# Row maxima one unit earlier, values products issued in pairs, and a rearranged preparation in an attention and mixture kernel

## The diff under test

In the preparation the units go by halves of the tokens (x, then v, for the first half, then for the second); VectorE takes the low half of the v weights over from GpSimd, computes the heads' coefficients after the first low parts of x, and takes the units in another order; GpSimd fills the second q_stack ahead of the first two experts' splits; ScalarE's splits come later, and the q and k products wait for each half of their weights by itself. SyncE waits for the high parts apart from the low ones and issues two of the three first spread loads (cwb) after those of k_stack. The row maxima of the first group start at unit 2 of the mixture instead of unit 3, and are spread over the units up to the same last one. In the attention the values products are issued after the scores of every even unit, for the two units before it; what follows them (evacuation, normalisation, turning, placing) comes one unit later, and the pieces of the projection are shifted by a unit. The diff, cut to these parts:

```diff
@@ -103,8 +103,8 @@
     return n // NATT * sum(map(len, ENTRY_HEADS)) + sum(map(len, ENTRY_HEADS[:n % NATT]))
 
 
-PIECES = [[(0, 0), (0, 1)], [(0, 2)], [(1, 0)], [(1, 1)], [(1, 2), (2, 0)], [(2, 1)], [(2, 2)],
-          [(0, 3), (1, 3)], [(3, 0)], [(3, 1)], [(3, 2)], []]
+PIECES = [[(0, 0), (0, 1)], [(0, 2)], [(1, 0)], [(1, 1)], [(1, 2), (2, 0)], [(2, 1)], [],
+          [(2, 2)], [(0, 3), (1, 3)], [(3, 0)], [(3, 1)], [(3, 2)]]
 
 
 def half_of(n):
...
@@ -141,7 +141,7 @@
 MAX_COST = [64 + len(u[5]) * u[3] for u in MAXU]
 
 
-MIX_FIRST = 3
+MIX_FIRST = 2
 TAIL = 3
 MIX_MAX = [range(0)] * MIX_FIRST + spread(MAX_COST, [1] * (len(MIXU) - TAIL - MIX_FIRST))
 ATT_SLOTS = [u[3] + 128 for u in ATTU]
...
@@ -293,17 +293,19 @@
         out_six = sem("out_six")
 
 
-        PREP = [("x", c, hf) for hf in range(2) for c in range(CC)] + [("v", t) for t in range(TT)] \
+        PREP = [u for hf in range(2) for u in [("x", c, hf) for c in range(CC)] + [("v", 4 * hf + t) for t in range(4)]] \
             + [("qk", b, hf) for b in (0, 1, 2) for hf in range(2)] + [("cw", hf) for hf in range(2)] \
             + [("qk", 3, hf) for hf in range(2)]
         unit = {u: i for i, u in enumerate(PREP)}
         LAST_X, LAST_V = unit[("x", CC - 1, 1)], unit[("v", TT - 1)]
-        FIRST_SPLITS = (("v", 5), ("v", 7))
-        ROUTE_AT = [unit[("qk", 0, 0)], unit[("qk", 0, 1)], unit[("qk", 1, 0)]]
+        FIRST_SPLITS = (("v", 7), ("qk", 0, 0))
+        ROUTE_AT = [unit[("qk", 0, 0)], unit[("qk", 0, 1)]]
+
+        LOW_ORDER = sorted((u for u in PREP if u[0] != "cw"), key=lambda u: u[0] != "x")
 
         def lows(i):
 
-            return sum(u[0] != "cw" for u in PREP[:i + 1])
+            return LOW_ORDER.index(PREP[i]) + 1
 
         block = ctx.enter_context(nc.Block())
 
...
@@ -372,17 +374,24 @@
                 sp.dma_start(cwb[f % 3][:, :], src.partition_broadcast(P)).then_inc(cwb_in[f % 3], 16)
 
             sp.wait_ge(stack_set, 2)
-            sp.wait_ge(prep_lo, lows(unit[("qk", 1, 1)]))
-            for i in range(3):
+            sp.wait_ge(prep_hi, unit[("qk", 1, 1)] + 1)
+            for i in (0, 1):
                 for r in range(2):
                     load_q(0, i, r)
+            sp.wait_ge(prep_lo, lows(unit[("qk", 1, 1)]))
+            for r in range(2):
+                load_q(0, 2, r)
             sp.wait_ge(cw_out, 16)
-            for f in range(3):
-                spread_weight(f)
-            sp.wait_ge(prep_lo, lows(unit[("qk", 3, 1)]))
-            for i in range(3):
+            spread_weight(0)
+            sp.wait_ge(prep_hi, unit[("qk", 3, 1)] + 1)
+            for i in (0, 2):
                 for r in range(2):
                     load_k(0, i, r)
+            sp.wait_ge(prep_lo, lows(unit[("qk", 3, 1)]))
+            for r in range(2):
+                load_k(0, 1, r)
+            for f in (1, 2):
+                spread_weight(f)
             for f in range(3, len(MIXU)):
                 spread_weight(f)
                 if f == 3:
...
@@ -431,8 +440,6 @@
             pool.wait_ge(few_in, 16)
             pool.tensor_tensor(wvr_raw[:, :, C:C + E], wvr_raw[:, :, C:C + E],
                                few[:, 2 * H:].unsqueeze(2).broadcast_to([P, CC, E]), ALU.mult).then_inc(wv_set, 1)
-            pool.wait_ge(wv_hi, 1)
-            pool.tensor_tensor(wT[1][:, :, 2 * C:], wvr_raw[:, :, :], wT[0][:, :, 2 * C:], ALU.subtract).then_inc(wv_lo, 1)
 
 
             def spread_heads(v, n):
...
@@ -447,8 +454,8 @@
             made = [act_t[c][:, :].rearrange("p (k h r d) -> p k h r d", k=2, h=H, r=2) for c in range(CC)]
             for c in range(CC):
                 pool.tensor_tensor(made[c][:, :, :, 0, :], std_part[c], spread_heads(k_std, 2), ALU.mult)
+                pool.wait_ge(xn_done, TT)
                 pool.tensor_tensor(made[c][:, :, :, 1, :], low_part[c], spread_heads(k_low[:, :], 2), ALU.mult)
-                pool.wait_ge(xn_done, TT)
                 for kind in range(2):
                     ins = pool.tensor_tensor(swapped[:, c, kind], low_part[c][:, 1 - kind],
                                              k_swap[:, :].unsqueeze(2).broadcast_to([P, H, R]), ALU.mult)
...
@@ -465,10 +472,10 @@
                 pool.tensor_tensor(egu[e % 2][1][:, :], eraw[:, e % 4, 0:2 * C], egu[e % 2][0][:, :], ALU.subtract)
                 pool.tensor_tensor(edn[e % 3][1][:, :], eraw[:, e % 4, 2 * C:3 * C], edn[e % 3][0][:, :],
                                    ALU.subtract).then_inc(ew_lo, 1)
+            for k in range(4):
+                pool.memset(qst[1][:, k, :].bitcast(F32), 0.0)
             split_expert(0)
             split_expert(1)
-            for k in range(4):
-                pool.memset(qst[1][:, k, :].bitcast(F32), 0.0)
             ones_stack(1)
             for c in range(2):
                 pool.wait_ge(pj_hi, c + 1)
...
@@ -557,8 +564,6 @@
             nc.scalar.activation(root[:, 0:4], veps[:, 0:4], ACT.Sqrt).then_inc(root_done, 1)
             act.wait_ge(wv_set, 1)
             nc.scalar.activation(wT[0][:, :, 2 * C:], wvr_raw[:, :, :], ACT.Copy).then_inc(wv_hi, 1)
-            act.wait_ge(var_done, 2)
-            nc.scalar.activation(root[:, 4:8], veps[:, 4:8], ACT.Sqrt).then_inc(root_done, 1)
 
             def split_expert(e):
 
...
@@ -576,8 +581,8 @@
                 if i == LAST_X + 1:
                     act.wait_ge(rvar_done, 1)
                     nc.scalar.activation(rroot[:, :], rveps[:, :], ACT.Sqrt).then_inc(rroot_done, 1)
-                if u in (("v", 0), ("v", 3)):
-                    c = u[1] // 3
+                if u in (("v", 4), ("v", 6)):
+                    c = u[1] // 2 - 2
                     act.wait_ge(weff_done, c + 1)
                     nc.scalar.activation(wT[0][:, c, 0:2 * C], act_t[c][:, :], ACT.Copy).then_inc(wqk_hi, 1)
                 act.wait_ge(prep_mm, i + 1)
...
@@ -594,6 +599,9 @@
                     for src, dst in prep_views(u, b):
                         ins = nc.scalar.activation(dst[0], src, ACT.Copy)
                     ins.then_inc(prep_hi, 1)
+                if u == ("x", CC - 1, 0):
+                    act.wait_ge(var_done, 2)
+                    nc.scalar.activation(root[:, 4:8], veps[:, 4:8], ACT.Sqrt).then_inc(root_done, 1)
                 if u in FIRST_SPLITS:
                     split_expert(FIRST_SPLITS.index(u))
                 if u in (("qk", 1, 0), ("qk", 1, 1)):
...
@@ -765,30 +773,32 @@
             measure(2)
             deviations(0)
             norm(range(TT // 2))
-            weigh()
             chain(measure(3))
             gather(1)
-            deviations(1)
-            norm(range(TT // 2, TT))
-
-            for i, u in enumerate(PREP):
+            dve.wait_ge(wv_hi, 1)
+            nc.vector.tensor_tensor(wT[1][:, :, 2 * C:], wvr_raw[:, :, :], wT[0][:, :, 2 * C:], ALU.subtract).then_inc(wv_lo, 1)
+
+            for u in LOW_ORDER:
+                i = unit[u]
                 b = bank[i % 8]
-                if u[0] == "cw":
-                    continue
                 if u == ("x", 0, 1):
                     router_square()
                 if u == ("v", 0):
+                    router_rms()
+                if u == ("v", 6):
                     dve.wait_ge(consts, 3)
                     nc.vector.tensor_reduce(top_half[:, :], identf[:, :].rearrange("p (h d) -> p h d", h=GH)[:, :, 0:HD],
                                             mybir.AxisListType.XY, ALU.add).then_inc(top_set, 1)
-                    router_rms()
-                if u in (("v", 1), ("v", 5)):
-                    c = u[1] // 4
+                if u in (("v", 4), ("v", 7)):
+                    c = u[1] // 7
                     dve.wait_ge(wqk_hi, c + 1)
                     nc.vector.tensor_tensor(wT[1][:, c, 0:2 * C], act_t[c][:, :], wT[0][:, c, 0:2 * C],
                                             ALU.subtract).then_inc(wqk_lo, 1)
                 if u[0] == "v" and u[1] % 2 == 0:
                     continue
+                if i == ROUTE_AT[0]:
+                    dve.wait_ge(prep_lo, lows(LAST_V))
+                    route_first()
                 dve.wait_ge(prep_hi, i + 1)
                 if u[0] == "v":
                     t = u[1] - 1
...
@@ -798,12 +808,13 @@
                 for src, dst in prep_views(u, b):
                     ins = nc.vector.tensor_tensor(dst[1], src, dst[0], ALU.subtract)
                 ins.then_inc(prep_lo, 1)
+                if u == ("x", CC - 1, 0):
+                    weigh()
+                    deviations(1)
+                    norm(range(TT // 2, TT))
                 if i == ROUTE_AT[0]:
-                    dve.wait_ge(prep_lo, lows(LAST_V))
-                    route_first()
+                    route_second()
                 if i == ROUTE_AT[1]:
-                    route_second()
-                if i == ROUTE_AT[2]:
                     route_third()
 
             def mix_gate(f):
...
@@ -642,8 +650,8 @@
```

(43 more changed lines are left out.)

## The computation

```python
def attention(xn, W_attn, W_proj, w_std, w_rec):
    fused = einsum('btc,fc->btf', xn, W_attn)          # Q_std, K_std, V, Q_low, K_low
    Qf_low = where(w_rec > 0.1, wr * K_low, ws * Q_low)  # ws, wr: roots of the weights of each head
    Kf_low = where(w_rec > 0.1, wr * Q_low, ws * K_low)
    Qf = concatenate([ws * Q_std, Qf_low], -1)
    Kf = concatenate([ws * K_std, Kf_low], -1)
    return einsum('btc,oc->bto', heads_joined(softmax(causal(Qf @ Kf.T / sqrt(16))) @ V), W_proj)

def mixture(xn, router_w, norm_w, gate_w, up_w, down_w):
    logits = (norm_w * xn * rsqrt(mean(xn * xn) + 1e-6)) @ router_w.T
    topw, topi = top_k(softmax(logits), 2)
    cw = zeros.at[tokens, topi].add(topw / sum(topw))
    a = silu(einsum('td,edf->tef', xn, gate_w)) * einsum('td,edf->tef', xn, up_w)
    return einsum('ted,te->td', einsum('tef,efd->ted', a, down_w), cw) * 4

xn = layernorm(x)
out = x + attention(xn, ...) + mixture(xn, ...)
```

## Baseline

| what | value |
|---|---|
| time, median of 3 (lowest to highest) | 249.54 us (249.46 to 249.88) |
| the profiled execution, its span | 249.83 us, 248.1 us |
| busy: TensorE, VectorE, GpSimd, ScalarE | 232.7, 177.5, 123.4, 118.0 us |
| chain that ended last: TensorE, VectorE, GpSimd, ScalarE | 54%, 19%, 7%, 6% |
| granted TensorE clock, 10 to 20 us and 20 to 240 us | 0.83, 1.00 |
| transfers, 40 to 50 us | engines' share 0.99, 266 GB/s |
| transfers of q_stack, k_stack, cwb | 128, 128, 256 KB each |

### Its profile

The page is one execution under the profiler, slowest core; times in us unless marked ns, Lnnn a source line. Parts: engine busy times, 40 slices in busy tenths (PEclk is TensorE's granted clock), DMA queues, the critical chain, the costliest instruction groups (busy, mean ns, idle before and its releaser), DMA issues.

```text
span 248.1 us, 4021 instructions
## 1 busy us (share of the span) xinstructions
PE 232.7 (94%) x1355; PEld 157.3 (63%) x1355; DVE 177.5 (72%) x514; ACT 118.0 (48%) x240; POOL 123.4 (50%) x173
## 2 busy tenths in 40 slices
PE   7769999999999999999999999999999999999993
PEld 2339877778888788788745555545554453666542
DVE  2996674587888768988679998899988995117033
ACT  2137853321202212000566666666666578785830
POOL 8168981876898947746142701537005370263100
PEclk9979999999999999999999999999999999999999
DMA  6913039997750799500000003950000000000102
GB/s 187 413 50 159 3 63 208 269 188 128 141 155 4 124 134 141 145 14 0 3 1 0 0 8 46 148 69 1 7 3 0 0 3 7 0 3 24 61 3 86
DMA packets 6990, 18.59 MB, mean 75 GB/s; under 512 B 1708, under 2 KB 2220, under 8 KB 6068
## 3 DMA queue, kind: packets, MB, share of 16 engines
q1 hardware_dynamic: 6376, 17.60, 32.3%
q10 hardware_dynamic: 592, 0.71, 0.9%
HBM read 10.77 MB, written 1.08 MB: 48 GB/s over the span
## 4 chain that ended last, share of the span: by engine, by line
PE 54%; DVE 19%; POOL 7%; ACT 6%; issue 5%; DMA 4%; SPq 4%; DVEq 0%; ACTq 0%
PE banks L1149 12%; PE banks L1078 11%; PE banks L1132 10%; PE banks L1053 9%; DVE banks L844 5%; PE banks L1093 5%; DVE mx L839 4%; ACT prob L642 3%; PE banks L1168 3%; DMA k_stack<-kT_hi 2%; DMA xs<-in_x 2%; PE banks L1035 2%; SPq L334 2%; ACT act_t L620 1%; POOL q_stack L471 1%
## 5 line engine op out<-in xcount | busy, mean ns | idle before, releaser
L642 ACT ACTIVATE prob<-banks 128x512 f32<-128x512 f32 (+2 forms) x160 | 76.9, 560 | 31.0 <-PE banks L1132 30.7
L1053 PE MATMUL banks<-k_stack,q_stack 128*128 128x512 f32 (+3 forms) x192 | 62.3, 355 | 2.0 <-DVE mx L839 1.2
L844 DVE CUSTOM_DVE_ANT_0 banks<-banks,mask_w 128x128 f32<-128x128 f32 (+3 forms) x128 | 59.5, 513 | 4.2 <-PE banks L1053 3.7
L504 POOL TENSOR_SCALAR_AFFINE_SELECT prob<-prob 128x256 f32<-128x256 f32 x64 | 25.3, 406 | 71.5 <-ACT prob L642 70.9
L1132 PE MATMUL banks<-q_stack,k_stack 128*128 128x512 f32 (+2 forms) x160 | 58.5, 404 | 0.0
L1132 PEld LDWEIGHTS banks<-q_stack,k_stack 128*128 128x128 f32 x160 | 28.6, 188 | 31.2 <-ACT prob L642 22.5
L839 DVE TENSOR_REDUCE mx<-banks 128x1 f32<-128x512 f32 x64 | 41.3, 683 | 5.5 <-PE banks L1053 5.4
L1149 PE MATMUL banks<-prob,v_aug 128*32 128x512 f32 (+3 forms) x384 | 40.9, 497 | 1.5 <-ACT prob L642 1.1
L1053 PEld LDWEIGHTS banks<-k_stack,q_stack 128*128 128x128 f32 x192 | 34.8, 188 | 10.8 <-DVE mx L844 3.4
L620 ACT ACTIVATE act_t<-banks 128x512 f32<-128x512 f32 x16 | 9.6, 598 | 46.4 <-PE banks L1078 46.3
L487 POOL TENSOR_TENSOR act_lo<-act_t,act_hi 128x512 fp32r<-128x512 f32 x15 | 19.4, 1291 | 15.6 <-DVE act_hi L827 15.6
(11 more groups left out here) (156 smaller groups left out, 337.3 us busy)
## 6 DMA issues: line engine op xcount, KB each, us to landing
cwb<-cw_scratch SPq DMA_DIRECT2D x16, 256.0 KB, 4.8
eraw<-in_w_exp SPq DMA_DIRECT2D x4, 768.0 KB, 7.5
q_stack<-qT_hi SPq DMA_DIRECT2D x16, 128.0 KB, 4.6
k_stack<-kT_hi SPq DMA_DIRECT2D x16, 128.0 KB, 4.9
xs<-in_x SPq DMA_DIRECT2D x1, 1024.0 KB, 4.9
q_stack<-qT_lo SPq DMA_DIRECT2D x8, 128.0 KB, 4.5
k_stack<-kT_lo SPq DMA_DIRECT2D x8, 128.0 KB, 5.6
xs<-in_x SPq DMA_DIRECT2D x3, 256.0 KB, 5.0
```

What stands on the lines that cost most here:

```text
L504: pool.affine_select(out=part, in_=part, compare_op=ALU.is_ge, fill=0.0, base=0, pattern=[[0, 2], [1, P]], channel_multiplier=-1).then_inc ...
L642: nc.scalar.activation(prob[n % 3][:, heads[0]:heads[-1] + 1, 0:w], STB[s % 4][:, 0:len(heads) * w].rearrange("p (h q) -> p h q", h=len(he ...
L844: ins = nc.vector.tensor_tensor_reduce(src, src, mask_w[:, HALF - w:HALF], 1.0, MASKED, ALU.add, ALU.max, mx[g % 2][:, piece, slot(hh), qt ...
L1053: ins = nc.tensor.matmul(max_bank(g, i)[:, j * wc:(j + 1) * wc], qst[g % 3][:, slot(hh), qt * P:(qt + 1) * P], kst[g % 3][:, hh // 2, k0:k ...
```

## On the chip

Change in run time: +2.0%.

The changed kernel takes 254.57 us (254.06 to 255.32) where the kernel before takes 249.50 (four executions of each): the ratio is 1.0204, with a 95% interval of 1.0175 to 1.0232. It is 5 us slower, outside the forecast range of 244.5 to 252.0 us. The profiled execution has a span of 252.9 us, 4.8 more than before.

A forecast was written before the change was run, and what follows sets the result against it. The prediction took the first row maxima's start in the mixture and TensorE's changes between scores and values in the attention as deciding: 249.5 + 2 - 3.5 = 248.0 us, range 244.5 to 252.0.

The forecast's parts named there:

- fewer maxima per unit: Mixture: spreading the first group's row maxima over more units gives back perhaps 1 us.
- The net cost in the mixture: Mixture: 3 us for resuming late in unit 2, less perhaps 1 us given back; net +2 us.
- the gain of the paired values products: Attention: one change between scores and values fewer in two units, up to about 6 us, taken as -3.5 us.
- The wait: Mixture unit 2: TensorE wants k_stack some 5 us before it lands; cost put at 4.6 - 1.6 = 3 us.
- The landing: Mixture: with two spread loads behind k_stack, TensorE resumes near 47 instead of 48.6 us, 1.6 us sooner.
- its case for a slower outcome: Unit 2's wait costs 4.6 us, idling lowers the clock, VectorE swallows the pairing's gain: about 252 us; slower 0.34.
- What the preparation gains vanishes in the wait: Ahead of mixture unit 2: whatever time the preparation saves is lost waiting for k_stack; no separate size given.
- the price of a change of kind on TensorE: Attention: changing between scores and values costs about 0.3 us per unit; 24 pairs save up to about 6 us.
- the cover for ScalarE: Attention: four score banks leave ScalarE just enough work to cover two values blocks; no separate size given.
- how little of the gain VectorE lets through: Attention: VectorE is busy 24.40 of 27.00 us in three of four groups, so only part arrives: 3.5 us.

## Looking back

### Why the prediction was wrong

**Outcome.** The kernel became 5 us slower (249.5 to 254.57 us), where 1.5 us faster was forecast. Main cause: the maxima moved to unit 2 want k_stack at 42.3 us, and it lands at 48.84. TensorE stands for 6.60 us and then runs at half its clock for some five microseconds more. Units 2 and 3 together take 19.49 us instead of 11.17: 8.3 us more; the wait is 6.6 of it and the slower products 1.9 (nine in 3.95 us, at full clock 2.08), and the rest of the two units is 0.2 us shorter. The shorter preparation gives 1.7 us back, units 4 to 15 give 0.8, and the attention 1.0. What is left is the 4.8 us by which the span grew. That the 0.8 come from fewer maxima per unit, as the prediction had it, is not shown: two kernels that are alike in these units differ by as much (66.99 and 67.84 us).

Two terms of the forecast's sum failed. The net cost in the mixture was put at 2 us and was 5.8; the gain of the paired values products was put at 3.5 us and was about 1. With these two the sum is 249.5 + 5.8 - 1.0 = 254.3 us.

**The wait was foreseen, its size was not.** The prediction saw that unit 2 would want the stack some 5 us before it landed, and it had the mechanism right. Two things made the wait dearer than it was priced.

- The landing. It was taken at 47 us, on the ground that two spread loads of 256 KB would go out behind k_stack. It was 48.84. GpSimd's fill ended 1.2 us later than before (35.07), which the prediction had only put as "no sooner". It looked to the wait for the normalised tiles, but that one was no longer than before (1.71 against 1.91 us); GpSimd now stood 4.15 us for the heads' coefficients, which VectorE computes later in the changed kernel. SyncE's issues follow the fill one by one, 13 of them from 35.08 to 43.7. So the last load went out only 0.29 us sooner than before (42.97 against 43.26), and it then took 5.87 us instead of 5.34, with three spread loads issued right behind it.
- The clock. The forecast's sum had no term for it; only its case for a slower outcome named it. The granted clock was 0.50 from 49 to 54 us, behind 6.60 idle microseconds. With matmuls of no use inside the wait it stayed at 1.00, the nine products took 2.12 us instead of 3.95, and the kernel took 252.81 us: about 1.8 us of the loss were the clock's, not the wait's. The Trainium skill, "TensorE: Matmul & The Clock Gate", section "What's actually happening", says that the array's clock is gated down to 1.2 GHz after idling. The trace agrees, with the granted clock of 0.50, which is that level.

**k_stack was not the only late transfer, as the prediction took it to be.** With the maxima back at unit 3, and all else as changed, the kernel still took 252.16 us. There the first spread weight reaches GpSimd at 44.09 us, after 42.32 before, and holds up unit 2's up product for 3.32 us, with a granted clock of 0.61 from 46.5 to 49 us behind it; the second and third come behind k_stack. In the changed kernel this lies under the longer wait for k_stack and is not seen. The two waits run at the same time, so taking one away gives back 2.4 us, not 5. From there, loading the three spread weights ahead of k_stack gave 1.5 us (250.61), and letting SyncE begin its loads ahead of the second k_stack's fill, without that, gave 2.4 (249.73). With both the kernel took 248.08 us, 0.6% under the kernel before, and units 2 and 3 took 11.57 us, against 11.17 before and 19.49 in the changed kernel. That closes the account: the loss is TensorE's waiting for SyncE's transfers in the first mixture units, and the lower clock that it brings. One reservation: the kernel before had its SyncE behind that fill too, so this last kernel is better than a plain return; what the early start would give the kernel before was not tried.

**"What the preparation gains vanishes in the wait" was right.** Unit 2 begins 1.70 us earlier in the changed kernel and nothing of it arrives at unit 3. With the waits taken away as above and the values products one unit at a time, the kernel took 248.30 us, against 249.94 for the kernel before on the same chip: 1.6 us for the preparation together with SyncE's early start. Of that, 1.3 us lie ahead of unit 2.

**The pairs were mis-sized: 3.5 us forecast, about 1 us measured.** From its first scores to the end of the span the attention takes 125.5 to 125.7 us in seven traces with pairs, and 126.5 to 126.6 in three without. By the times themselves the pairs gave 1.8 us in one comparison and 0.2 in the other; the stage's length is the steadier measure, since 0.8 of the 1.8 lay in the mixture, where the kernels do not differ. Three things were wrong in this term.

First, the price of a change of kind on TensorE. The prediction took the whole excess over the spacing inside a block, about 0.3 us per unit, as this price (24 pairs at 0.3 us would be 7.2 us, where it wrote about 6). Two values blocks of 512 columns in a row take 1.86 us up to the next scores, alone they take twice 0.99, so on the side of the values one change less saves 0.12 us.

Second, the cover for ScalarE. The prediction took four banks of scores as just enough work for ScalarE to last through two values blocks. ScalarE's timeline where the third group ends, before and after:

```profile
207.40 6.31 ACT L642 ACTIVATE prob<-banks 128x512 f32<-128x512 f32 x12 [0.55 <-PE banks L1132]
```

```profile
214.25 4.03 ACT L650 ACTIVATE prob<-banks 128x512 f32<-128x512 f32 x8 [0.97 <-PE banks L1145]
```

Before, twelve exponentials ran end to end; now ScalarE stands 0.97 us ahead of eight. The eight scores that stand together took 3.05 us there, where 1.13 us had been the length of four: only four banks hold scores, so the second four go no faster than the exponentials empty them (eight in 4.03 us). Two units took 1.86 + 3.05 = 4.91 us, where before two scores blocks and two values blocks took 4.24.

Third, how little of the gain VectorE lets through; the prediction let 3.5 of 6 us pass. In the three groups with row maxima the period (from a values block to the same block of the next group) went from 31.28 to 31.19 us; VectorE is busy for 27 to 28 of it with and without pairs, and TensorE for over 30:

```profile
130.00:161.30 31.30, 30.88 (x194) 16.75 (x187) 28.02 (x93) 20.61 (x43) 10.00 (x24) 1.00 0.27 40
```

```profile
135.00:166.20 31.20, 30.63 (x187) 16.53 (x187) 26.96 (x89) 20.66 (x44) 8.76 (x21) 1.00 0.27 39
```

The first window is of the kernel before, the second of the changed one, each the length of a group. The weight loads of the two kinds of scores show what TensorE waits for; behind the last bar stand the idle time ahead of them over the whole span and what ended most of it. Transposed scores and row scores, before (L1132, L1053) and after (L1145, L1066):

```profile
L1132 PEld LDWEIGHTS banks<-q_stack,k_stack 128*128 128x128 f32 x160 | 28.6, 188 | 31.2 <-ACT prob L642 22.5
L1053 PEld LDWEIGHTS banks<-k_stack,q_stack 128*128 128x128 f32 x192 | 34.8, 188 | 10.8 <-DVE mx L844 3.4
```

```profile
L1145 PEld LDWEIGHTS banks<-q_stack,k_stack 128*128 128x128 f32 x160 | 29.0, 188 | 18.1 <-issue 10.1
L1066 PEld LDWEIGHTS banks<-k_stack,q_stack 128*128 128x128 f32 x192 | 34.9, 191 | 26.3 <-DVE mx L855 9.0
```

In the two windows above, one group each, the loads of the transposed scores waited 6.2 us for exponentials before and none is listed after; those of the row scores waited 1.0 us for VectorE's maxima before and 5.7 us after. So the pairs did take the 6.2 us of waits for ScalarE away, and 4.7 us came back as waits for VectorE. That VectorE's maxima alone keep the period is still not shown: TensorE itself is busy for over 30 of the 31 us, and no run made the maxima cheaper. The period saves 0.09 us per group; where the rest of the 1.0 us comes from, in the first and the last group, is not shown either.

### What to carry to other kernels

Before work is moved earlier, list every transfer that it and its neighbours need, with the time at which each lands, and not only the one on the chain: a wait that lies under a longer one shows only when the longer one is gone. A transfer's landing is set by what starts its queue and by all that the queue issues first, so speeding up the engine that consumes it buys nothing until that start moves too. When a change lets TensorE idle, price the slower stretch behind the gap along with the gap itself: here it was 1.9 us behind 6.60. And when one engine's wait is taken away, look which engine is next: here the wait went from ScalarE to VectorE.

### What the runs showed of the hardware

- Issues add up: one SyncE issue takes about 0.6 us, and the 13 loads of q_stack, cwb and k_stack take from 35.08 to 43.7 us to send, longer than any one of them takes to land (3.3 to 5.9 us). The Trainium skill, "DMA: Bandwidth & Descriptors", section "Issuing engines are not separate DMA queues", calls the time to initiate a transfer usually small beside the transfer. One by one the trace agrees (about 0.6 against 3.3 to 5.9 us, for loads of 128 and 256 KB); it is the row of 13 behind one another that set when the last one went out.
- The clock's cost is a term of its own: 27 matmuls on zeros in an idle gap, of no use to the result, made the kernel about 1.8 us faster (254.57 to 252.81 us).
- Two values blocks in four column groups, one behind the other, cost only 0.12 us less than with scores between them (1.86 against 1.98 us).
- The granted clock fell behind shorter waits as well: 0.61 from 46.5 to 49 us behind 3.32 us, and from 47 to 50 us behind 4.00 us; it was 1.00 from 47 to 51.3 us in the run whose longest wait there was 1.00 us.
